# Products that wait for high parts first, and a few moved slots, in a two-layer graph attention kernel

**Profile.** One profiled execution on the slowest core, in us unless ns is written; L12 is line 12 of the kernel. 1 busy time (PEld: TensorE's weight loads), 2 busy tenths in 40 slices (PEclk: granted clock), 3 DMA queues, 4 the chain that ended last, 5 costly groups with the idle time before them and its releaser, 6 DMA issues.

```text
span 298.1 us, 6451 instructions; the slowest of 8 cores (295.6 to 298.3 us)
## 1 busy us (share of the span) xinstructions
PE 275.0 (92%) x2180; PEld 185.0 (62%) x2180; DVE 225.2 (76%) x590; ACT 227.1 (76%) x556; POOL 113.0 (38%) x105
## 2 busy tenths in 40 slices
PE   7789989899999979999999998999999999987980
PEld 7548755567575648677657565857757646454660
DVE  2186578655969677987479887798887799989893
ACT  4357789787899784697678989369888999987732
POOL 1384597211238653628537505120404501121112
PEclk9978999999999988999999997899999999999997
DMA  7991079886077383238226719103825608456202
GB/s 137 281 246 59 1 187 230 179 184 167 3 164 194 78 196 98 81 89 195 72 70 159 195 39 210 36 2 85 198 76 128 154 2 184 102 136 163 93 0 107
DMA packets 18688, 37.12 MB, mean 125 GB/s; under 512 B 4320, under 2 KB 10208, under 8 KB 18656
## 3 DMA queue, kind: packets, MB, share of 16 engines
q1 hardware_dynamic: 18656, 36.72, 50.4%
HBM read 12.06 MB, written 1.57 MB: 46 GB/s over the span
## 4 chain that ended last, share of the span: by engine, by line
PE 66%; DVE 8%; SPq 7%; DMA 6%; issue 6%; ACT 4%; POOL 2%; ACTq 0%; DVEq 0%; POOLq 0%
PE ps_work L721 27%; PE ps_s L830 14%; PE ps_work L838 12%; SPq L490 7%; PE ps_work L869 6%; PE ps_work L857 5%; DVE minus_s L1072 4%; DMA moved_probs<-swapped 3%; DMA oT<-in_L_gnn_Wk_dram 3%; DVE swapped L1091 2%; POOL xT_lo L591 2%; PE ps_work L886 1%; ACT minus_s L972 1%; ACT xT_hi L964 1%; PE ps_work L751 1%
## 5 line engine op out<-in xcount | busy, mean ns | idle before, releaser
L1072 DVE CUSTOM_DVE_ANT_0 minus_s<-ps_s,bias 128x512 f32<-128x512 f32 x192 | 123.0, 683 | 46.8 <-PE ps_s L830 36.7
L972 ACT ACTIVATE minus_s<-minus_s,minus_max 128x512 f32<-128x512 f32 x192 | 137.3, 717 | 24.3 <-DVE minus_max L1072 19.7
L838 PEld LDWEIGHTS ps_work<-ident,minus_s 128*128 128x128 f32 x416 | 48.1, 143 | 30.3 <-issue 16.1
L830 PE MATMUL ps_s<-k_sb,q_sb 32*128 32x512 f32 x384 | 64.0, 645 | 2.8 <-ACT q_sb L958 1.0
L838 PE MATMUL ps_work<-ident,minus_s 128*128 128x128 f32 x416 | 63.4, 282 | 2.6 <-ACT minus_s L972 0.8
L986 ACT ACTIVATE turned_probs<-ps_work 128x512 f32<-128x512 f32 x90 | 52.8, 586 | 14.0 <-PE ps_work L838 14.0
L1091 DVE STREAM_TRANSPOSE swapped<-minus_s 128x512 f32<-128x512 f32 x88 | 57.2, 686 | 1.3 <-ACT minus_s L972 1.3
L972 ACT ACTIVATION_READ_ACCUMULATOR minus_s<-minus_s,minus_max 128x1 f32 x192 | 36.8, 192 | 0.0
L830 PEld LDWEIGHTS ps_s<-k_sb,q_sb 32*128 32x128 f32 x384 | 19.7, 183 | 17.2 <-issue 9.5
L587 POOL TENSOR_SCALAR bias<-raw 128x512 f32<-128x512 f32 x8 | 15.5, 1933 | 27.7 <-DMA raw<-in_adj_dram 16.9
L869 PE MATMUL ps_work<-moved_probs,v_sb 128*32 128x256 f32 x352 | 21.3, 382 | 2.3 <-DMA moved_probs<-swapped 2.1
(11 more groups left out here) (100 smaller groups left out, 343.9 us busy)
## 6 DMA issues: line engine op xcount, KB each, us to landing
moved_probs<-swapped SPq DMA_DIRECT2D x176, 128.0 KB, 2.4
raw<-in_adj_dram SPq DMA_DIRECT2D x7, 512.0 KB, 4.1
x_rows<-in_x_dram SPq DMA_DIRECT2D x2, 768.0 KB, 9.0
out_dram<-x_rows SPq DMA_DIRECT2D x8, 192.0 KB, 2.1
turned_probs<-in_x_turned_dram SPq DMA_DIRECT2D x3, 256.0 KB, 4.5
scratch<-in_x_turned_dram SPq DMA_DIRECT2D x1, 768.0 KB, 7.4
turned_probs<-in_L_gnn_Wv_dram SPq DMA_DIRECT2D x1, 576.0 KB, 10.6
x_rows<-in_L_gnn_Wo_dram SPq DMA_DIRECT2D x1, 576.0 KB, 7.7
```

The costliest lines, as they stand in the source:

```text
L830: pe.matmul(ps_s[:, t % GH, :], q_sb[rows, g, P * c:P * c + P], k_sb[rows, g, :], start=True, stop=True, tile_position=(HD * h, 0)).then_i ...
L838: mm = pe.transpose(to[:, P * kc:P * kc + P], probs[:, t // GH % HELD, t % GH, P * kc:P * kc + P], ident[:])
L972: act.activation(probs[:, t // GH % HELD, t % GH, :], minus_s[:, t // GH % HELD, t % GH, :], ACT.Exp, bias=minus_max[at], scale=-1.0, accu ...
L1072: dve.tensor_tensor_reduce(minus_s[:, t // GH % HELD, t % GH, :], ps_s[:, t % GH, :], bias[:, 2 * half + c, :], -1.0, BIG, ALU.add, ALU.mi ...
```

**Timings so far.**

| | before |
|---|---|
| time, median of 3 runs | 300.22 us (299.68 to 301.04) |
| time of the profiled execution | 300.12 us |
| its span, slowest core (the 8 cores) | 298.3 us (295.6 to 298.3) |
| TensorE (PE) busy | 275.0 us, 92% |
| VectorE busy | 225.2 us, 76% |
| ScalarE busy | 227.1 us, 76% |
| GpSimd busy | 113.0 us, 38% |
| chain that ended last | PE 66%, DVE 8%, the DMA queue 7%, DMA 6%, issue 6%, ACT 4%, POOL 2% |

**Reference program.**

```python
# layer 0, per graph: x is 512 x 384, adj is 512 x 512, 12 heads of 32
q, k, v = x @ Wq.T, x @ Wk.T, x @ Wv.T + bv
scores = q @ k.T * 384**-0.5 + (adj + adj)
p = softmax(where(row_nonzero, scores, -inf))          # nan_to_num
x = layernorm(x + (p @ v) @ Wo.T + bo)
# layer 1, on the result
q, k, v = x @ Wq + bq, x @ Wk + bk, x @ Wv + bv
scores = where(adj > 0, q @ k.T / sqrt(32) + beta * adj, -9e15)
x = layernorm(x + softmax(scores) @ v)
```

**Modification.** In `products`, the caller can give a wait that runs ahead of each matmul of the third triple, and the order of the second and third triple can be swapped, so that the low part of the operand that is made late is read in the last triple. The q, k and v products of layer 1 wait for the high part of x at their start and for the low part at the last triple; the w product does the same with the attended rows. Several slots of side jobs, of the high parts of the attended rows, of a layer norm and of the last copies are moved.

```diff
@@ -44,8 +44,8 @@
     (0, 0): [
         ("v", "own", 0, 0), ("v", "own", 1, 3), ("v", "own", 2, 4), ("k", "own", 1, 4), ("v", "own", 3, 5),
         ("q", "own", 1, 10), ("q", "own", 2, 15), ("k", "own", 2, 15), ("v", "next", 0, 25),
-        ("v", "next", 1, 28), ("q", "next", 0, 29), ("k", "next", 0, 31), ("v", "next", 2, 32),
-        ("q", "next", 1, 34), ("k", "next", 1, 44), ("v", "next", 3, 46)],
+        ("q", "next", 0, 27), ("v", "next", 1, 28), ("k", "next", 0, 31), ("v", "next", 2, 32),
+        ("q", "next", 1, 34), ("v", "next", 3, 42), ("k", "next", 1, 44)],
     (0, 1): [
         ("q", "own", 2, 1), ("k", "own", 2, 10), ("r", "post", 0, 11), ("r", "post", 1, 12),
         ("r", "post", 2, 13), ("w", "post", 0, 17), ("w", "post", 1, 18), ("w", "post", 2, 20),
@@ -54,19 +54,19 @@
         ("k", "next", 0, 33), ("k", "next", 1, 34), ("q", "next", 0, 35), ("q", "next", 1, 38),
         ("v", "next", 3, 45)],
     (1, 0): [
-        ("q", "own", 2, 1), ("k", "own", 2, 1), ("r", "post", 0, 9), ("r", "post", 1, 11),
+        ("q", "own", 2, 1), ("k", "own", 2, 1), ("r", "post", 0, 9), ("r", "post", 1, 12),
         ("r", "post", 2, 14), ("w", "post", 0, 18), ("w", "post", 1, 18), ("w", "post", 2, 20),
         ("w", "post", 3, 21), ("x", "next", 0, 24), ("x", "next", 1, 26), ("v", "next", 0, 27),
         ("x", "next", 2, 27), ("v", "next", 1, 28), ("x", "next", 3, 30), ("v", "next", 2, 32),
-        ("q", "next", 0, 35), ("k", "next", 0, 36), ("k", "next", 1, 42), ("q", "next", 1, 45),
+        ("q", "next", 0, 35), ("k", "next", 0, 37), ("k", "next", 1, 42), ("q", "next", 1, 45),
         ("v", "next", 3, 46)],
     (1, 1): [
         ("q", "own", 2, 3), ("k", "own", 2, 14), ("n", "post", 0, 16), ("n", "post", 1, 18),
-        ("n", "post", 2, 28), ("n", "post", 3, 30), ("m", "own", 0, 40), ("m", "own", 1, 43)],
+        ("n", "post", 2, 28), ("n", "post", 3, 30), ("m", "own", 0, 39), ("m", "own", 1, 46)],
 }
 
 
-SPLIT_ATTENDED = (13, 14, 15)
+SPLIT_ATTENDED = (11, 14, 15)
 
 BIAS_SLOTS = (38, 39, 45, 47)
 
@@ -74,7 +74,7 @@
 
 MEAN_AT = ((20, 21, 22, 24), (20, 20, 24, 24))
 
-NORMED_AT = ((23, 25, 27, 29), (23, 24, 26, 26))
+NORMED_AT = ((23, 25, 27, 29), (23, 24, 26, 28))
 
 NORMED_SLOT = 36
 
@@ -86,11 +86,11 @@
 
 LATE_AT = (41, 43, 47)
 
-LATE_COPY_AT = (41, 46)
+LATE_COPY_AT = (41, 45)
 
 DVE_LAG = 1
 
-LAST_ON_ACT = (33, 36, 39, 40, 42, 48)
+LAST_ON_ACT = (33, 36, 39, 40, 42, 46)
 
 SWAPPED = (2, 2)
 
...
@@ -712,12 +708,16 @@
 
         @block.tensor
         def _(pe):
-            def products(ps, a, b, part, of):
-
-                terms = [(s, m, t) for s, m in ((a[0], b[0]), (a[0], b[1]), (a[1], b[0])) for t in range(G)]
+            def products(ps, a, b, part, of, late=0, wait_for_low=None):
+
+                high_low, low_high = (a[0], b[1]), (a[1], b[0])
+                order = ((a[0], b[0]), low_high, high_low) if late else ((a[0], b[0]), high_low, low_high)
+                terms = [(s, m, t) for s, m in order for t in range(G)]
                 size = -(-len(terms) // of)
                 for k, (s, m, t) in enumerate(terms):
                     if k // size == part:
+                        if k >= 2 * G and wait_for_low is not None:
+                            wait_for_low(t)
                         mm = pe.matmul(ps, s(t), m(t), start=(k == 0), stop=(k == len(terms) - 1))
                 return mm
 
@@ -725,6 +725,10 @@
 
                 lead, (a, b) = at[:-1], at[-1]
                 return lambda t: tile[(slice(None), *lead, t, slice(a, b))]
+
+            def low_part_of_x(unit, chunks):
+
+                return lambda t: pe.wait_ge(job_out["x"].sem, job_out["x"].at(unit, chunks))
 
             def first_query_product(ps_job):
 
@@ -755,23 +759,28 @@
                     if kind == "q" and i == unit.layer == unit.graph == 0:
                         mm = first_query_product(ps_job)
                     else:
-                        pe.wait_ge(job_out["x"].sem, job_out["x"].at(unit, x_parts(unit)))
+                        if unit.layer:
+                            pe.wait_ge(job_hi["x"].sem, job_hi["x"].at(unit, C))
+                        else:
+                            pe.wait_ge(job_out["x"].sem, job_out["x"].at(unit, G))
                         if unit.layer or i:
                             pe.wait_ge(w_pool_out.sem, 5 + m if unit.layer else 1 + m)
                         else:
                             pe.wait_ge(first_lo_out.sem, 1 + m)
                         mm = products(ps_job, [cols(t, m, (P * i, P * i + P)) for t in w],
-                                      [cols(t, (0, N)) for t in xT], part, of)
+                                      [cols(t, (0, N)) for t in xT], part, of, late=1,
+                                      wait_for_low=low_part_of_x(unit, C) if unit.layer else None)
                 elif kind == "v":
                     if unit.layer and part == 0:
-                        pe.wait_ge(job_out["x"].sem, job_out["x"].at(unit, i + 1))
+                        pe.wait_ge(job_hi["x"].sem, job_hi["x"].at(unit, i + 1))
                     elif i == 0 and part == 0:
                         pe.wait_ge(job_out["x"].sem, job_out["x"].at(unit, G))
                     if i == 0 and part == 0:
                         weights_split, count = (w_pool_out, 4) if unit.layer else (first_lo_out, 3)
                         pe.wait_ge(weights_split.sem, count)
                     mm = products(ps_job[:, 0:D], [cols(t, (P * i, P * i + P)) for t in xT],
-                                  [cols(t, 2, (0, D)) for t in w], part, of)
+                                  [cols(t, 2, (0, D)) for t in w], part, of,
+                                  wait_for_low=low_part_of_x(unit, i + 1) if unit.layer else None)
                 elif kind == "m":
                     if i == 0:
                         pe.wait_ge(o_out.sem, o_out.at(unit, 2 * (G - 1)))
@@ -796,9 +805,10 @@
                 elif kind == "w":
                     if i == 0:
                         pe.wait_ge(w_pool_out.sem, 3)
-                        pe.wait_ge(att_lo_out.sem, att_lo_out.at(unit, G))
+                        pe.wait_ge(att_hi_out.sem, att_hi_out.at(unit, G))
                     mm = products(ps_job[:, 0:D], [cols(t, (P * i, P * i + P)) for t in (attT_hi, attT_lo)],
-                                  [cols(t, (0, D)) for t in (wo_hi, wo_lo)], part, of)
+                                  [cols(t, (0, D)) for t in (wo_hi, wo_lo)], part, of,
+                                  wait_for_low=lambda t: pe.wait_ge(att_lo_out.sem, att_lo_out.at(unit, t + 1)))
                 if part == of - 1:
                     mm.then_inc(job_ready[kind].sem, 1)
```

More of the change, by code:

```diff
@@ L369, in weighed_at @@
             return (post, G - 1) if post is not None and slot == its_slot else None
-        def x_parts(unit):
-            return C if unit.layer else G
         def key(kind, unit, i):
```

**After the run.** Faster: a run takes 1.6% less time than it did.

| | before | after |
|---|---|---|
| time, median | 300.4 us (299.7 to 301.6, 6 runs) | 296.06 us (294.9 to 296.5, 6 runs) |
| ratio | | 0.984, 95% interval 0.981 to 0.987 |
| span of the profiled execution, slowest core | 298.3 us | 294.5 us |
| granted clock, mean of each core | 0.958 to 0.971 | 0.971 to 0.982 |

A forecast was written before the change was run, and what follows sets the result against it. The prediction took TensorE to bound the kernel where the change acts. Its terms, 0.9 (first graph) - 1.5 (second graph's gap) - 1.2 (clock) - 0.6 (last copy), summed to -2.4 us: 297.8 us, range 294.8 to 301.0.

The forecast's parts named there:

- TensorE bounds the stretch and its gaps are the target: Where the change acts, TensorE is busy 92% of the span; idles 1.48 and 1.01 us before layer-0 graphs' first w products.
- In the first graph the moved high part stalls ScalarE, and the w product starts 0.9 us later instead of 1.5 earlier: First layer-0 graph: ScalarE waits at slot 11, third high part ends near 110.3 us, w product starts about 0.9 us later.
- The second graph brings 1.5 us for the gap and, of 2.4 for the clock, "half, 1.2": Second layer-0 graph, w product: 1.5 us off for the wait, 1.2 us off as half of 2.4 us lost to the clock.
- The last copy on ScalarE takes 0.6 us off the end: End of the kernel: one of VectorE's last copies, 0.57 us on the chain, goes to idle ScalarE, 0.6 us off.
- The other moved slots, the q, k and v waits and the waits ahead of single matmuls come to nothing: Other slots: nothing; waits ahead of single matmuls: at most 0.4 us more in all, cancelled by layer 1's earlier v products.
- The way to 302.5 us: ScalarE's stall spreads over the first graph's turns, lowers the clock, costs 4 us instead of 0.9; second graph gains only 1.0.

The follow-up runs named there:

- the old tail: The kernel after, but in the last unit the weighing m, the late copy of o and the last copies at their old slots: 295.22 us, ratio 0.983.

**Why the prediction was right in direction and range, and too small.**

The prediction said 297.8 us, 2.4 below the time then known; measured were 296.06 against 300.4, 4.3 below.

The main cause of the gain is TensorE's gap ahead of the w products, which their finer wait closed, together with the half clock around it. TensorE stood 0.8 to 1.5 us for a low part that GpSimd makes from the high part in 1.27 us, though only the last third of the product reads it. With the w product's finer wait and the moved slots, and nothing of the q, k and v waits, the kernel took 295.8 us, ratio 0.9835, the whole gain; with the q, k and v waits alone 300.68, ratio 0.9997; with the moved slots alone 300.34, ratio 0.9985; with all the finer waits and the old slots 296.62, ratio 0.986. With the old slots and the w product's finer wait alone it took 298.2 us, ratio 0.992; what would have made up the rest there is open. In the second graph the first w product starts 2.2 us earlier on the median core, and from it to the last one takes 6.5 us instead of 8.4, since no core falls to a granted clock of 0.5 where all 8 did: 4.1 us together. How the half clock hangs on the gap is open in part: before, on six of the 8 cores it began ahead of the large gap, behind or in a gap of 0.3 us, and with all the finer waits and the old slots that small gap stayed and one core of 8 fell.

The Trainium skill ("GPSIMD Engine Reference", section "3.1 Elementwise — side-by-side cycle accounting") puts GpSimd at about twice VectorE's time for an elementwise pass over two inputs. The trace agrees, 1.27 us for the low part against 0.69 for a two-input pass of VectorE, both of 128x512.

Point by point:

- **TensorE bounds the stretch and its gaps are the target.** Right: the second graph's gap (1.01 us on the slowest core) is gone on all cores, and the last transposes start 4.1 us earlier, as the last w product does.
- **In the first graph the moved high part stalls ScalarE, and the w product starts 0.9 us later instead of 1.5 earlier.** The mechanism was right: ScalarE stood 3.96 us, the third high part ended at 110.64 us (forecast 110.3), the product started 1.3 us later on the median core. The term was mis-sized: the cost was not 0.9 us but none, the last w product started 0.3 us earlier than before, as its products now ran at full clock. The stretch of half clock (3.4 us), which had lain on the products from about 110 us, began near 106 us on seven cores, behind the stall and ahead of the products. And putting the high part back at slot 13 alone started the products 2.6 us earlier and left the time at 296.02. There TensorE stood up to 2.3 us near 122 us for rows whose inverse deviation GpSimd made only after splitting layer-1 weights. With that inverse deviation made ahead of the split, the same kernel took 294.0 us (four runs, on another chip).
- **The second graph brings 1.5 us for the gap and, of 2.4 for the clock, "half, 1.2".** Here the main step was mis-sized: 1.9 and 1.8 us were measured, 3.8 together in place of 2.7. (The start moved by 2.2 us, 0.3 of it won in the first graph.) Half the clock's cost was counted; all of it came back, on all cores. The trace before could not tell which: with the gap of 1.24 us and no small gap ahead of it, as the moved slots alone leave it, three of 8 cores fell, so a half return was possible. The start itself moved by more than the gap, which was 0.9 us on the median core: the smaller gap of 0.3 us ahead of the turn went too, and the scoring ahead of it took 2.6 instead of 3.1 us, as it also did with the moved slots alone (with the waits alone it stayed at 3.1).
- **The last copy on ScalarE takes 0.6 us off the end.** Not borne out. With the old tail the kernel took 295.22 us, no longer than after. A row on the chain was counted in full, though TensorE's transposes and the weighing ahead of it took its place.
- **The other moved slots, the q, k and v waits and the waits ahead of single matmuls come to nothing.** Right for the waits: 18 w matmuls took 3.37 us with them and 3.38 without, so nothing is seen of the 0.4 us allowed for them, for which no row stood; the q, k and v waits alone gave 0.9997. For the other moved slots no run moved them alone; with all of them the ratio was 0.9985.
- **The way to 302.5 us**, a stall that spreads and lowers the clock again: the stall did spread to TensorE (it stood 1.85 and 0.53 us for ScalarE's copies) and the clock did fall behind it on seven cores. It cost nothing that shows: on all 8 cores the first w product starts 0.15 us after ScalarE ends the third high part, so ScalarE set its start, and the core that kept its full clock stood 1.01 us for it.

So the sum of 0.9 - 2.7 - 0.6 us came out, on the median core, as about -0.3 - 3.8 - 0. Of the 1.7 us between them 1.1 is the second graph; the cost that did not come in the first (1.2 us) outweighed the gain that did not come at the end (0.6 us). That these two errors had opposite signs is luck.

**What to carry to other kernels.**

Where a product is a sum of terms and one operand's part comes late from a slow engine, order the terms so that it is read last and wait for it there; count the gap that closes and the half clock that stood around it, since here the start moved by 2.2 us and the clock gave back 1.8. Where the metric is the slowest core, a half clock on a few cores of 8 can cost as much as one on all: with the moved slots alone the median core's span fell by 2.1 us and the slowest core's did not. Look at every core, and close the gap wholly. And follow an earlier start to the next fixed arrival (a weight's DMA and the passes queued on it), for it takes back what is won ahead of it.

**What was not expected of the hardware.**

- In the second graph a gap of 0.8 to 1.3 us ahead of the w product plus one of 0.3 ahead of the turn before it came with a stretch at 0.5 on all 8 cores, on six of them before the larger gap began; the one of 1.24 us alone on 3 of 8; the one of 0.32 alone on 1 and on 3 of 8 in two kernels; no gap over 0.05 us, on none. These are one execution of each kernel.
- The stretches lasted 3.4 or 6.8 us, and the same gap on different cores of one execution gave none, the short or the long one. With the moved slots alone the runs took 297.6 to 301.7 us and with w's finer wait alone 296.7 to 299.6, while after took 294.9 to 296.5; but the kernel after with w's finer wait only, which has no gap ahead of the second graph's w products, took 294.6 to 297.4, so the gap is not the only source of scatter. Between 270 and 277 us two cores fell in each of four kernels, after included, behind a wait of 1.8 to 2.0 us for moved probabilities.
- A stretch at 0.5 costs nothing where another engine sets the next start: in the first graph 7 cores had it near 106 us, TensorE was busy there for 3.5 to 4.0 of 4 us, and the w product still began 0.15 us after ScalarE's high part, as on the core without it.
